# One stack of copies per quad, and the output projection one quad later, in the first attention of a four-layer kernel

**Trace summary.** The page is one execution under the profiler, slowest core; times in us unless marked ns, Lnnn a source line. Parts: engine busy times, 40 slices in busy tenths (PEclk is TensorE's granted clock), DMA queues, the critical chain, the costliest instruction groups (busy, mean ns, idle before and its releaser), DMA issues. The chain is left out here.

```text
span 2113.5 us, 44750 instructions
## 1 busy us (share of the span) xinstructions
PE 1636.0 (77%) x11768; PEld 1217.4 (58%) x11768; DVE 1675.7 (79%) x4420; ACT 1396.8 (66%) x4344; POOL 1149.4 (54%) x1560
## 2 busy tenths in 40 slices
PE   3888888881899999796999998866666666666476
PEld 2666666660566666583666666664455455555365
DVE  4887777775899998545999996656699999999744
ACT  2988788884687777634777876546755555555545
POOL 1665565661577767104776764000189899999500
PEclk9999999995899999997999999988888888889788
DMA  5000000000000000000000000000233444334001
GB/s 157 18 2 2 2 2 2 1 2 0 1 1 0 0 0 1 1 0 0 2 0 0 0 0 2 1 0 4 86 139 142 152 144 153 145 139 159 20 12 40
DMA packets 28876, 80.90 MB, mean 38 GB/s; under 512 B 6868, under 2 KB 19264, under 8 KB 20416
## 3 DMA queue, kind: packets, MB, share of 16 engines
q1 hardware_dynamic: 28736, 79.44, 10.6%
HBM read 76.81 MB, written 2.62 MB: 38 GB/s over the span
## 5 line engine op out<-in xcount | busy, mean ns | idle before, releaser
L1571 PE MATMUL ps<-Y,ident 128*128 128x256 f32 x1024 | 293.0, 445 | 164.8 <-POOL Y L1455 98.9
L1571 PEld LDWEIGHTS ps<-Y,ident 128*128 128x128 f32 x1024 | 222.7, 225 | 231.4 <-POOL Y L1455 111.8
L760 POOL TENSOR_SCALAR w_probs<-w_probs,w_sum 128x192 f32<-128x192 f32 (+1 forms) x512 | 244.5, 496 | 190.8 <-DVE w_sum L894 190.6
L1497 ACT ACTIVATE ps<-m_dt,m_A 128x255 f32 (+1 forms) x512 | 213.3, 462 | 202.0 <-DVE ps L1528 134.3
L442 POOL TENSOR_SCALAR a_probs<-a_probs,a_sum 128x256 f32<-128x256 f32 x512 | 243.3, 495 | 168.2 <-DVE a_sum L544 168.0
L1449 POOL TENSOR_TENSOR Y<-m_bcb,m_du 128x1024 f32<-128x1024 f32 x128 | 301.1, 2369 | 31.2 <-PE ps L1571 30.5
L811 ACT ACTIVATE w_probs<-w_scores,w_min 128x192 f32<-128x192 f32 (+1 forms) x512 | 212.2, 417 | 100.5 <-DVE w_min L888 99.5
L483 ACT ACTIVATE a_probs<-a_scores,a_min 128x256 f32<-128x256 f32 x512 | 253.6, 501 | 19.2 <-DVE a_min L538 19.2
L538 DVE CUSTOM_DVE_ANT_0 a_scores<-ps,a_dist 128x256 f32<-128x256 f32 x512 | 186.5, 420 | 58.2 <-PE ps L622 32.5
L750 POOL TENSOR_TENSOR w_rs<-w_qk,w_xpos 128x256 f32<-128x256 f32 x256 | 207.3, 840 | 33.0 <-DVE w_qk L864 30.6
L1528 DVE TENSOR_TENSOR_SCAN ps<-ps,Y 128x1024 f32<-128x1024 f32 x96 | 219.7, 2289 | 3.1
(11 more groups left out here) (181 smaller groups left out, 3848.8 us busy)
## 6 DMA issues: line engine op xcount, KB each, us to landing
m_bcb<-m_bc_rows SPq DMA_DIRECT2D x64, 1024.0 KB, 4.6
X<-in_x SPq DMA_DIRECT2D x4, 512.0 KB, 6.6
out_x<-X SPq DMA_DIRECT2D x8, 256.0 KB, 2.3
w_qkv<-in_wqkv SPq DMA_DIRECT2D x2, 768.0 KB, 4.5
a_copies_in<-in_copies SPq DMA_DIRECT2D x1, 1024.0 KB, 7.2
g_w<-in_w SPq DMA_DIRECT2D x2, 341.0 KB
a_rope<-in_rope SPq DMA_DIRECT2D x1, 512.0 KB, 3.8
w_wo<-in_wo SPq DMA_DIRECT2D x2, 256.0 KB, 4.9
```

What stands on the lines that cost most here:

```text
L760: e.tensor_scalar(pr, pr, SM[:, m, s, j:j + 1], 1.0, ALU.mult, ALU.mult).then_inc(S["n_ready"], 1)
L1497: e.activation(decay(k)[:, n * SEQ + 1:(n + 1) * SEQ], DT[:, ch, bass.ds(i, 1), 1:SEQ].rearrange("p a s -> p (a s)"), ACT.Exp, scale=A[:, ...
L1571: ins = e.matmul(ps[:, ABANK + m, ch * SEQ:(ch + 1) * SEQ], ident[:, :], HB[:, k % NH, n, :], start=(k == 0 and n == 0), stop=(k == NPC - ...
```

**Timings so far.**

- median of three runs: 2119.52 us
- the profiled execution's own time: 2115.32 us
- its span, first to last instruction: 2113.5 us
- TensorE busy (matmul / weight load): 1636.0 us, 77% / 1217.4 us, 58%
- VectorE busy: 1675.7 us, 79%
- ScalarE busy: 1396.8 us, 66%
- GpSimd busy: 1149.4 us, 54%
- mean granted TensorE clock: 0.917
- first attention, place in the span: about 20 to 460 us

**Computes.**

```python
def _L0_attn_ref(x, Wq, Wk, Wv, Wo):           # 16 heads of 8 channels
    q, k, v = heads of x @ Wq.T, x @ Wk.T, x @ Wv.T
    q, k = _rope(q, sin, cos), _rope(k, sin, cos)
    scores = einsum('bhqd,bhkd->bhqk', q, k) / sqrt(8)
    scores = scores + slopes[h] * -abs(pos_q - pos_k)
    out = einsum('bhqk,bhkd->bhqd', softmax(scores), v)
    return out @ Wo.T
```

**Patch.** The matmuls of stacks zero and one stay in steps six and seven of the sequence ahead, one stack in each (both were in step six); those of stacks two and three go from step seven to steps zero and one of the sequence itself, right behind the scores. The copies follow: VectorE copies stack zero at the end of step six and stack two at the end of step zero, ScalarE stack one ahead of the exponentials of step seven and stack three behind the eviction of step one. TensorE's output projection of the sequence behind goes from step five to step six.

```diff
@@ -496,11 +496,13 @@
                         def step(n, before, cur, ahead):
                             if ahead is not None:
                                 prepare(*ahead, n)
+                                if n == 7:
+                                    spread(*ahead, 1)
                             if cur is not None:
                                 exps(*cur, n)
                             lagged(evac, 3, n, before, cur)
-                            if ahead is not None and n in (6, 7):
-                                spread(*ahead, 2 * (n - 6) + 1)
+                            if cur is not None and n == 1:
+                                spread(*cur, 3)
                             if before is not None:
                                 finish(*before, n)
                         run(e, step)
@@ -525,11 +527,11 @@
                                 e.wait_ge(S["high_ready"], i + 1)
                                 e.tensor_tensor(QKl[:, :, :].rearrange("p a t -> p (a t)"), QK[:, :, :].rearrange("p a t -> p (a t)"),
                                                 QKh[:, :, :].bitcast(F32).rearrange("p a t -> p (a t)"), ALU.subtract).then_inc(S["low_ready"], 1)
-                            if n in (6, 7):
-                                s = 2 * (n - 6)
-                                e.wait_ge(S["x_psum"], i * 4 + s + 1)
-                                past(e, S["s_psum"], (i - 1) * NQ)
-                                e.tensor_copy(QKX[:, u, s, :, :].rearrange("p a t -> p (a t)"), ps[:, XBANK, :]).then_inc(S["x_even"], 1)
+
+                        def spread(i, u, s):
+                            e.wait_ge(S["x_psum"], i * 4 + s + 1)
+                            past(e, S["s_psum"], (i - 1) * NQ)
+                            e.tensor_copy(QKX[:, u, s, :, :].rearrange("p a t -> p (a t)"), ps[:, XBANK, :]).then_inc(S["x_even"], 1)
 
                         def move(i, u, q):
                             past(e, S["p_ready"], 4 * (i * NQ + q - 1))
@@ -568,6 +570,10 @@
                                 finish(*before, n)
                             if ahead is not None:
                                 prepare(*ahead, n)
+                            if ahead is not None and n == 6:
+                                spread(*ahead, 0)
+                            if cur is not None and n == 0:
+                                spread(*cur, 2)
                         run(e, step)
 
                     @block.tensor
@@ -597,19 +603,21 @@
                                     ins = e.matmul(ps[:, XBANK + 1, t * P:(t + 1) * P], xT[:, t * P:(t + 1) * P], W[:, 4, :], start=True, stop=True)
                                 ins.then_inc(S["v_psum"], 1)
                             if n in (6, 7):
-                                for s in (2 * (n - 6), 2 * (n - 6) + 1):
-                                    if s == 0:
-                                        e.wait_ge(S["low_ready"], i + 1)
-                                        e.wait_ge(S["rot_k"], i + 1)
-                                    elif s == 1:
-                                        e.wait_ge(S["vm_ready"], i * 4 + 4)
-                                    else:
-                                        e.wait_ge(S["x_odd"] if s % 2 else S["x_even"], i * 2 + 1)
-                                    for x in range(2):
-                                        for m, part in enumerate((QKh, QKl)):
-                                            ins = e.matmul(ps[:, XBANK + s % 2, x * SEQ:(x + 1) * SEQ], copies[:, s, 2 * x + m, :], part[:, x, :],
-                                                           start=(m == 0), stop=(m == 1))
-                                    ins.then_inc(S["x_psum"], 1)
+                                copy_out(i, n - 6)
+
+                        def copy_out(i, s):
+                            if s == 0:
+                                e.wait_ge(S["low_ready"], i + 1)
+                                e.wait_ge(S["rot_k"], i + 1)
+                            elif s == 1:
+                                e.wait_ge(S["vm_ready"], i * 4 + 4)
+                            else:
+                                e.wait_ge(S["x_odd"] if s % 2 else S["x_even"], i * 2 + 1)
+                            for x in range(2):
+                                for m, part in enumerate((QKh, QKl)):
+                                    ins = e.matmul(ps[:, XBANK + s % 2, x * SEQ:(x + 1) * SEQ], copies[:, s, 2 * x + m, :], part[:, x, :],
+                                                   start=(m == 0), stop=(m == 1))
+                            ins.then_inc(S["x_psum"], 1)
 
                         def scores(i, u, q):
                             gp, qt, rp = quads[q]
@@ -648,7 +656,7 @@
                             ins.then_inc(S["pv_done"], 1)
 
                         def finish(i, u, n):
-                            if n == 5:
+                            if n == 6:
                                 e.wait_ge(S["oT_ready"], i + 1)
                                 for t in range(TPB):
                                     ins = e.matmul(ps[:, OBANK + u, t * P:(t + 1) * P], OT[:, t * P:(t + 1) * P], W[:, 5, :], start=True, stop=True)
@@ -657,6 +665,8 @@
                         def step(n, before, cur, ahead):
                             if cur is not None:
                                 scores(*cur, n)
+                                if n in (0, 1):
+                                    copy_out(cur[0], n + 2)
                             if before is not None:
                                 finish(*before, n)
                             if ahead is not None:
```

**Estimate beforehand.** Around the change, ScalarE and TensorE in turn were taken to limit the first attention. Eight times 0.8 and seven times 0.15 make 7.5 us, less about 1 us: 2119.5 + 6.5 = 2126 us, between 2116 and 2135.

**Effect.** Run time stayed within half a per cent, up by 0.35%.

Over 20 runs the changed kernel takes 2127.97 us (median), the kernel before 2118.01 us, also over 20. The ratio is 1.0035, with a 95% interval from 1.0021 to 1.0050: slower, by a third of a per cent. The times of the changed kernel lie in two groups, nine from 2117.49 to 2121.42 us and eleven from 2127.16 to 2133.9 us; those of before lie together, from 2114.68 to 2122.55 us. The profiled execution of the changed kernel took 2128.77 us and is of the upper group.

A forecast was written before the change was run, and what follows sets the result against it.

The forecast's parts named there:

- The wait that it named: First attention: the query projection of the sequence ahead waits for stack three's copy, which reads its bank, until 317.1, not 316.27.
- The query projection starts 0.8 us later: Between loop heads: stack three's copy ends at 316.99, so the projection starts at 317.1 instead of 316.27, on the path.
- The evictions come 0.48 us earlier: ScalarE, first attention: with stack three's copy gone from 310.74, everything behind it comes its slot of 0.48 us earlier.
- strongest way to the other side: TensorE reaches the query projection after stack three is out; 0.48 us stays gained fifteen times: about 2112 us; faster: chance 0.14.
- The projection's move: Output projection to quad six, where TensorE waits for the low halves anyway: worth nothing.
- the shorter waits of TensorE in quads six and seven: TensorE's waits inside these quads go, but ScalarE sets the pace there: no gain claimed.
- Eight sequences at 0.8 us: Eight of fifteen sequences with another ahead each lose 0.8 us by the later query projection.
- seven at 0.15 us: At the loop's head, seven sequences each lose 0.15 us: the query projection starts at 291.27 instead of 291.12.
- less 1 us for the fill: The shorter fill of the first sequence returns about 1 us.

**Why the prediction was right.**

It forecast 2126 us, slower, and 2128 us was measured. The wait that it named is the cause that the runs show; that the size came out is in part chance. The main cause is this wait: ScalarE's copy of stack three, put back behind an eviction in step one, frees its PSUM bank so late that the next sequence's query projection, which writes that bank, stands still for 1.29 us on a stretch that TensorE paces. With that one copy moved ahead of the exponentials of the same step, and all else of the change kept, the kernel took 2109.8 us, 0.9953 of the time before, where the change took 2126.4 us on the same chip.

- **The query projection starts 0.8 us later, and the sequence takes as much longer.** Right: it started 15.02 us behind the copy of the high halves, which ScalarE makes once in a sequence, instead of 14.15 us, so 0.87 us later, and a sequence took 26.0 instead of 25.16 us. The way to see it was to ask where in ScalarE's order the copy comes to stand and which engine next needs what it frees; the traces of before held both times.
- **The evictions come 0.48 us earlier, and this is worth as much where no wait takes it back.** Right: the eviction came 0.47 us earlier in the changed kernel, and with the copy ahead of the exponentials a sequence took 24.66 us, 0.5 us less than before. This is the gain that the prediction priced at 2112 us as its strongest way to the other side. It had thought of TensorE coming late enough for the copy; the runs reached it by putting the copy early enough for TensorE, at 2109.8 us.
- **The projection's move and the shorter waits of TensorE in quads six and seven bring nothing.** Right: with the projection alone moved the kernel took 2118.4 us against 2118.5 us. For the waits the trace speaks and no run of their own: the scores of quad zero came 1.3 us earlier, and ScalarE's exponentials on them only by the 0.48 us of the copy's slot.
- **Eight sequences at 0.8 us and seven at 0.15 us, less 1 us for the fill.** The eight are right, and give 6.8 us (0.85 each). The rest of the sum is not: up to the third of these copies of the high halves the profiled execution lost 1.5 us (84.19 instead of 82.71 us) where 1 us was to be won, and of the seven only five are loop heads, the sequences in which the kernel's loop starts anew. At these the query projection was to start 0.15 us later. It started about 0.7 us earlier where the clock of before was full, since ScalarE's idle time there went from 3.5 to 2.5 us, which the prediction did not foresee and no run explains. The lower clock behind it took this back: the mean of the heads moved by 0.1 us only, with heads from 29.4 to 32.4 us before the change.
- **What the sum left out is the clock.** Behind the new wait the granted clock fell to about a half in three of the eight sequences in one profiled execution and in six of eight in another, which adds 1.6 us to each (27.6 instead of 26.0 us): 4.9 and 9.8 us. With two useless matmuls in the wait it never fell in those sequences, and the kernel took 2119.0 us, the time of before within 0.2% either way. So the wait alone, 6.8 us in the eight sequences, is about paid for by what is won outside of them, and the measured loss hangs on wait and clock together. Of that gain the traces show the earlier projection at the heads, where one at full clock took 28.7 instead of 29.4 us, and 0.6 us at the end, from the last copy of the high halves to the end of the stage (37.4 instead of 38.0 us); how the rest divides is not settled, since the heads spread as widely from trace to trace as they differ.
- **The number is in part chance.** A cost left out, the clock, stands against gains left out. Nine of the twenty runs, with a median of 2120.1 us, took hardly longer than the kernel before, and the median is 2128 us because the other eleven lie from 2127 us on.

The Trainium skill, TensorE: Matmul & The Clock Gate, Part 1, says that the array's clock has two levels, 1.2 and 2.4 GHz, that the lower is the default and that activity releases it. The trace agrees in the levels: 1.00 ahead of the wait, 0.50 in the 3.5 us behind the query projection at four of the changed kernel's five loop heads; behind the wait it was 0.53 on average over 3.55 us.

**What to carry to other kernels.**

When an instruction moves down in an engine's program order, everything it passes gains its slot, and whoever waits for what it frees loses the part of the distance that its own slack does not cover: find that reader's or writer's own start in the trace and compare. Here the copy moved down by 5.7 us, and the query projection started 0.87 us later. A copy that frees a PSUM bank belongs ahead of long work whose result is needed later: here this was worth 1.35 us in a sequence. And a wait of a microsecond on TensorE is to be counted with the matmuls behind it at half the clock, which may cost more than the wait: here 1.62 us where the clock fell, against 0.85 us for the wait.

**What the runs showed of the hardware.**

A single idle stretch of 1.29 us, in a stage where TensorE was busy before (3.59 of 3.90 us) and after, was followed by a half clock in some sequences and not in others of the same execution, with the same instructions around it. With two matmuls in that stretch, 1.13 us together, whose result nothing uses, the clock was 1.00 in all eight of these sequences of the one execution profiled.

One copy's place in ScalarE's order was worth 0.48 us although the copy itself lasts 0.59 us, since the next instruction starts before its end. The Trainium skill, ScalarE: Activation LUTs, section "What ACT_TABLE_LOAD costs", says that instructions of this kind issued back to back overlap by about 93 ns; here it is 0.10 to 0.12 us (318.31 less 317.83 against 0.59 is 0.11).
